# A build-time schedule is re-packed from both ends, nine steps are shifted, and weight transposes become steps

**Profiler page.** One profiled execution on the slowest core, in us unless ns is written; L12 is line 12 of the kernel. 1 busy time (PEld: TensorE's weight loads), 2 busy tenths in 40 slices (PEclk: granted clock), 3 DMA queues, 4 the chain that ended last, 5 costly groups with the idle time before them and its releaser, 6 DMA issues.

```text
span 1783.6 us, 24879 instructions
## 1 busy us (share of the span) xinstructions
PE 1583.1 (89%) x8400; PEld 753.0 (42%) x8400; DVE 1349.7 (76%) x2782; ACT 1015.8 (57%) x1939; POOL 674.3 (38%) x1027
## 2 busy tenths in 40 slices
PE   5658899999999999999999999989989988899983
PEld 2423332543454345424543454335333323457762
DVE  4168899689978987899799869987889952636770
ACT  1321466576757675767676667765766667134332
POOL 4111301104641453145314531443355354228882
PEclk7776899999999999999999989999999989989995
DMA  4271242042315321432153214321352010125336
GB/s 139 92 184 70 89 118 74 28 142 80 110 46 160 88 78 43 138 113 78 46 153 95 78 46 128 108 78 54 112 143 87 33 55 22 42 65 100 74 39 199
DMA packets 131732, 161.70 MB, mean 91 GB/s; under 512 B 18780, under 2 KB 98401, under 8 KB 131606
## 3 DMA queue, kind: packets, MB, share of 16 engines
q1 hardware_dynamic: 115734, 148.61, 27.8%
q0 software_dynamic: 13568, 7.31, 3.0%
q10 hardware_dynamic: 2304, 4.20, 0.6%
HBM read 103.36 MB, written 58.52 MB: 91 GB/s over the span
## 4 chain that ended last, share of the span: by engine, by line
PE 41%; DVE 22%; POOL 13%; ACT 7%; issue 6%; DMA 6%; SPq 4%; POOLq 0%; DVEq 0%; ACTq 0%
PE bank L1483 8%; DVE gmax L2078 7%; POOL t_d L1317 7%; PE bank L1452 7%; PE bank L1471 6%; PE bank L1407 6%; PE bank L1327 3%; DVE cmax L2016 3%; ACT prob L1834 3%; DMA kv_d<-lqkv 2%; PE bank L1520 2%; PE bank L1399 2%; DVE ls L2112 2%; PE bank L1510 1%; PE bank L1421 1%
## 5 line engine op out<-in xcount | busy, mean ns | idle before, releaser
L1834 ACT ACTIVATE prob<-bank 128x512 f32<-128x512 f32 x1024 | 576.7, 596 | 298.2 <-PE bank L1471 295.5
L2078 DVE TENSOR_REDUCE gmax<-bank 128x1 f32<-128x512 f32 x1024 | 659.4, 681 | 34.6 <-PE bank L1452 33.5
L1452 PE MATMUL bank<-k_stack,q_stack 96*128 96x512 bf16 x1024 | 396.2, 396 | 51.7 <-DVE gmax L2078 35.2
L1471 PE MATMUL bank<-q_stack,k_stack 99*128 99x512 bf16 x1024 | 387.7, 388 | 27.4 <-ACT prob L1834 22.9
L1483 PE MATMUL bank<-prob,v_tok 128*32 128x512 f32 x2048 | 279.5, 619 | 0.0
L1239 POOL TENSOR_TENSOR lprod<-ql_tok,kv_win 128x640 f32<-128x640 f32 x64 | 100.3, 1588 | 404.7 <-DMA ql_tok<-ql_d 397.1
L1452 PEld LDWEIGHTS bank<-k_stack,q_stack 96*128 96x128 bf16 x1024 | 100.7, 99 | 306.9 <-DVE gmax L2078 209.3
L1471 PEld LDWEIGHTS bank<-q_stack,k_stack 99*128 99x128 bf16 x1024 | 99.8, 99 | 191.5 <-ACT prob L1834 127.8
L1317 POOL DMA_INDIRECT t_d<-kv_win,token_e x80 | 129.2, 1614 | 53.7 <-DVE kv_win L2419 29.6
L1246 POOL TENSOR_TENSOR lprod<-ls,kv_win 128x640 f32<-128x640 f32 x64 | 82.3, 1306 | 155.9 <-DVE ls L2133 155.5
L1407 PE MATMUL bank<-cv_tok,cprob 128*128 128x129 f32 x960 | 125.1, 284 | 4.1 <-ACT cprob L1783 2.0
(11 more groups left out here) (276 smaller groups left out, 2460.9 us busy)
## 6 DMA issues: line engine op xcount, KB each, us to landing
kv_win<-kv_d SPq DMA_DIRECT2D x32, 1280.0 KB, 5.7
kv_d<-lqkv SPq DMA_DIRECT2D x64, 128.0 KB, 1.9
gparts_d<-cprob SPq DMA_DIRECT2D x24, 256.0 KB
gparts_d<-parts SPq DMA_DIRECT2D x24, 256.0 KB
q_stack<-gparts_d SPq DMA_DIRECT2D x32, 192.0 KB, 3.0
k_stack<-gparts_d SPq DMA_DIRECT2D x16, 384.0 KB, 5.1
rows_d<-rows SPq DMA_DIRECT2D x10, 528.0 KB
cprob<-rows_d SPq DMA_DIRECT2D x8, 660.0 KB, 4.7
```

The costliest lines, as they stand in the source:

```text
L1452: mm(max_ps[max_bank(n)][:, :], q_stack[quad][0:KROWS, h, i * P:(i + 1) * P], key_slot(b, quad)[0:KROWS, h, j * HN:(j + 1) * HN], start=Tr ...
L1471: mm(score_ps[n % 2][:, :], key_slot(b, quad)[0:KM, h, j * P:(j + 1) * P], q_stack[quad][0:KM, h, half * HN:(half + 1) * HN], start=True, ...
L1834: nc.scalar.activation(prob[:, g % 2, h, :], score_ps[n % 2][:, :], ACT.Exp).then_inc(exp_made, 1)
L2078: v.tensor_reduce(gmax[:, h, i, j:j + 1], max_ps[max_bank(n)][:, :], AX.X, ALU.max)\
```

**Old kernel.**

| | us |
|---|---|
| median of 3 runs | 1784.18 (1779.56 to 1786.01) |
| the profiled execution's own time | 1785.38 |
| its span | 1783.6 |
| TensorE (PE) busy | 1583.1 (89%) |
| VectorE (DVE) busy | 1349.7 (76%) |
| ScalarE (ACT) busy | 1015.8 (57%) |
| GpSimd (POOL) busy | 674.3 (38%) |
| chain that ended last: PE, DVE, POOL | 41%, 22%, 13% of the span |

**Task.**

```python
def conv(x):                                   # x: (8, 128, 1024)
    q, k, v = wq @ x + bq, wk @ x + bk, wv @ x + bv   # 16, 16, 128 channels
    return x + v @ softmax(q.T @ k, axis=-1).T
def hybrid(x):                                 # x: (8, 1024, 128) tokens
    g = global_mha(x, heads=8)                 # head width 16, 1024 x 1024 scores
    l = local_mha(x, heads=4, window=5)
    f = silu(concat(g, l) @ fus_w1.T + fus_b1) @ fus_w2.T + fus_b2
    x = layer_norm(x + f) * gn_g + gn_b
    h = silu(x @ ffn_w1.T + ffn_b1) @ ffn_w2.T + ffn_b2
    return layer_norm(x + h) * fn_g + fn_b
def moe(h):                                    # 8192 tokens, top 1 of 8 experts, capacity 1280
    e, p, pos = route(softmax(h @ gate_w + gate_b))
    return (relu(h[e] @ w1[e] + b1[e]) @ w2[e] + b2[e]) * p * (pos < 1280)
t = tokens(conv(x)); t = t + hybrid(ln(t)); t = t + moe(ln(t)); return t.T
```

**Change tried.** The list scheduler's plan becomes a first draft. It is packed again from its end (each part as late as it can be), then from its front in the order of those late starts, each part into the first gap of its engine that holds it. Then, for each of nine entries (step, batch, us), the sort key of that step's parts is moved, the plan is packed from the front by the keys, and justified again. Each transposed weight is a step of its own on TensorE and VectorE, and the products behind them are the step "fold"; the table gives the issue of the weight loads 15.0 + 2.5 us in place of 3.0 + 15.0. The second half's stats_t waits in the plan for the first half's norm_t. The three lists of step names are cut.

```diff
@@ -111,7 +111,9 @@
 PARTS = {
     "score_tile": [("pe", 0.22, 0.22), ("act", 0.54, 0.1)],
     "pv_group": [("pe", 1.0, 0.25)],
-    "weights": [("sp", 3.0, 15.0), ("pe", 8.0, 0.2), ("dve", 8.0, 0.2), ("act", 0.1, 0.2)],
+    "weights": [("sp", 15.0, 2.5)],
+    "weight": [("pe", 0.25, 0.3), ("dve", 0.25, 0.1)],
+    "fold": [("pe", 1.6, 0.3), ("dve", 2.0, 0.2), ("act", 0.1, 0.2)],
     "o_copy": [("act", 0.55, 0.2)],
     "max_tile": [("pe", 0.22, 0.22), ("dve", 0.6, 0.1)],
     "guard": [("dve", 1.3, 0.1), ("pe", 0.11, 0.3)],
@@ -191,10 +193,68 @@
 GUARD_LANDS = 7.0
 STACKS_LAND = 9.0
 
+FIRST_WEIGHTS, WEIGHTS = 3, 20
+SHIFTS = [
+    ("end_norm_u", 3, -6.0), ("stats_u", 6, -25.0), ("x_tokens", 1, 12.0), ("end_ranks", 7, 25.0),
+    ("a_channels", 1, -3.0), ("conv_guard", 6, 3.0), ("conv_guard", 7, -6.0), ("end_o_tokens", 7, 12.0),
+    ("logits", 5, -3.0),
+]
+
 KEEP_OVER = 0.6
 KEEP_SHARE = 0.75
 KEEP_TAKES = 0.22
 KEEP_AT_END = 40
+
+
+def first_gap(starts, ends, at, time):
+
+    n, end = 0, len(ends)
+    while n < end:
+        mid = (n + end) // 2
+        if ends[mid] <= at + 1e-9:
+            n = mid + 1
+        else:
+            end = mid
+    while n < len(starts) and starts[n] < at + time - 1e-9:
+        at = max(at, ends[n])
+        n += 1
+    return n, at
+
+
+def packed(parts, waits, order, backwards):
+
+    taken, at = {}, [0.0] * len(parts)
+    for k in order:
+        engine, time, arrives = parts[k][:3]
+        if backwards:
+            t = arrives + max([at[x] + parts[x][1] for x in waits[k]], default=0.0)
+        else:
+            t = max([at[x] + parts[x][1] + parts[x][2] for x in waits[k]], default=0.0)
+        starts, ends = taken.setdefault(engine, ([], []))
+        n, t = first_gap(starts, ends, t, time)
+        starts.insert(n, t)
+        ends.insert(n, t + time)
+        at[k] = t
+    return at
+
+
+def justified(parts, before, opens, at):
+
+    span = max(t + p[1] + p[2] for t, p in zip(at, parts))
+    back = packed(parts, opens, sorted(range(len(parts)), key=lambda k: (-at[k] - parts[k][1], -k)), True)
+    late = [span - t - p[1] for t, p in zip(back, parts)]
+    return packed(parts, before, sorted(range(len(parts)), key=lambda k: (late[k], k)), False)
+
+
+def shifted(parts, before, opens, at, what, batch, us):
+
+    key = list(at)
+    for k, (_, _, _, (b, step), chain) in enumerate(parts):
+        if b == batch and what in (step[0], "chain " + chain):
+            key[k] += us
+        key[k] = max([key[k]] + [key[x] + 1e-6 for x in before[k]])
+    at = packed(parts, before, sorted(range(len(parts)), key=lambda k: (key[k], k)), False)
+    return justified(parts, before, opens, at)
 
 
 class Steps:
@@ -244,7 +304,7 @@
                 if engine == "pe":
                     part_of[n, "read"] = len(parts) + (1 if k + 1 < len(PARTS[step[0]]) else 0)
                 part_of[n, "end"] = len(parts)
-                parts.append((engine, time + BESIDES[engine], arrives, (ahead, step)))
+                parts.append((engine, time + BESIDES[engine], arrives, (ahead, step), chain))
                 early.append(EARLIER.get(chain, 0.0))
                 ready.append(from_)
                 before.append(b)
@@ -253,31 +313,37 @@
             way[k] += parts[k][1] + parts[k][2]
             for b in before[k]:
                 way[b] = max(way[b], way[k])
-        done, free, orders = {}, {}, {}
+        free, starts = {}, [0.0] * len(parts)
         opens, left = [[] for _ in parts], [len(b) for b in before]
         for k, b in enumerate(before):
             for x in b:
                 opens[x].append(k)
         todo = [k for k in range(len(parts)) if not left[k]]
         while todo:
-            at = {}
-            for k in todo:
-                at[k] = max([free.get(parts[k][0], 0.0), ready[k]] + [done[b] for b in before[k]])
+            at = {k: max([free.get(parts[k][0], 0.0), ready[k]]
+                         + [starts[b] + parts[b][1] + parts[b][2] for b in before[k]]) for k in todo}
             first = min(at.values())
             k = min((k for k in at if at[k] <= first + TOGETHER), key=lambda k: (-way[k] - early[k], k))
-            engine, time, arrives, step = parts[k]
-            gap = at[k] - free.get(engine, 0.0)
-            if engine == "pe" and self.keeps_on and step[1][0].startswith("end_") and gap > KEEP_OVER:
-                orders[engine].append((step[0], ("end_keep_on", int(gap * KEEP_SHARE / KEEP_TAKES))))
-            self.keeps_on |= step == self.keep_from
-            free[engine] = at[k] + time
-            done[k] = at[k] + time + arrives
-            orders.setdefault(engine, []).append(step)
+            free[parts[k][0]] = at[k] + parts[k][1]
+            starts[k] = at[k]
             todo.remove(k)
             for x in opens[k]:
                 left[x] -= 1
                 if not left[x]:
                     todo.append(x)
+        starts = justified(parts, before, opens, starts)
+        for what, batch, us in SHIFTS:
+            starts = shifted(parts, before, opens, starts, what, batch, us)
+        done = {k: starts[k] + parts[k][1] + parts[k][2] for k in range(len(parts))}
+        free, orders = {}, {}
+        for k in sorted(range(len(parts)), key=lambda k: (starts[k], k)):
+            engine, time, _, step, _ = parts[k]
+            gap = starts[k] - free.get(engine, 0.0)
+            if engine == "pe" and self.keeps_on and step[1][0].startswith("end_") and gap > KEEP_OVER:
+                orders[engine].append((step[0], ("end_keep_on", int(gap * KEEP_SHARE / KEEP_TAKES))))
+            self.keeps_on |= step == self.keep_from
+            free[engine] = starts[k] + time
+            orders.setdefault(engine, []).append(step)
         return orders
 
 
@@ -315,7 +381,7 @@
 
 
 def conv_exp(s, a, h, j, ps, *before):
-    s.add("head", a, ("conv_exp", h, j), (a, ("conv_guard",)), (a, ("weights",)), (a - 1, ("split_low", 1)),
+    s.add("head", a, ("conv_exp", h, j), (a, ("conv_guard",)), (a, ("fold",)), (a - 1, ("split_low", 1)),
           *before, banks=ps)
 
 
@@ -324,7 +390,7 @@
 
 
 def conv_norm(s, a, h):
-    s.add("head", a, ("stats_t", h), (a, ("conv_pv", HT * h + HT - 1)))
+    s.add("head", a, ("stats_t", h), (a, ("conv_pv", HT * h + HT - 1)), *([(a, ("norm_t", 0))] if h else []))
     s.add("head", a, ("norm_t", h), (a, ("stats_t", h)), (a - 1, ("keep",)))
 
 
@@ -501,6 +567,9 @@
     s = Steps()
     s.add("x", 0, ("load_x",))
     s.add("x", 0, ("weights",))
+    for i in range(FIRST_WEIGHTS, WEIGHTS):
+        s.add("x", 0, ("weight", i), (0, ("weights",)), banks=MAX_PS)
+    s.add("x", 0, ("fold",), (0, ("weight", WEIGHTS - 1)))
     head_a(s, 0, EARLY_PS)
     s.add("x", 1, ("load_x",), (0, ("conv_v", 1)))
     first_conv(s, 0, EARLY_PS)
@@ -913,6 +982,7 @@
 
         NAT = [("cqk", None, 2 * D), ("cv", wv, P), ("bias", None, len(BIAS_ROWS))]
         FIRST = len(NAT)
+        assert FIRST == FIRST_WEIGHTS
         NAT += [(f"g{i}", g_in_w[i * C:(i + 1) * C, :], P) for i in range(3)]
         NAT += [(f"l{i}", t_in_w[i * C:(i + 1) * C, :], P) for i in range(3)]
         NAT += [(f"f1{m}{k}", fus_w1[m * C:(m + 1) * C, k * C:(k + 1) * C], P) for m in range(2) for k in range(2)]
@@ -920,6 +990,7 @@
         NAT += [(f"n1{m}", ffn_w1[m * C:(m + 1) * C, :], P) for m in range(2)]
         NAT += [(f"n2{k}", ffn_w2[:, k * C:(k + 1) * C], P) for k in range(2)]
         NAT += [("b1", b1.rearrange("e (f p) -> (e f) p", p=P), E * FC)]
+        assert len(NAT) == WEIGHTS
         WO = {"g": len(NAT), "t": len(NAT) + 1}
         f1T = [hid[:, k, 0:2 * C] for k in range(2)]
         TARGET = {"cqk": cqkT[:, :], "cv": cvw[:, :]}
@@ -1339,10 +1410,11 @@
                 transpose_weight(i)
             pe.wait_ge(weights_used, FIRST)
 
-            def weights(b):
+            def weight(b, i):
                 pe.wait_ge(weights_in, (WEIGHT_LOADS - FIRST_LOADS) * 16)
-                for i in range(FIRST, len(NAT)):
-                    transpose_weight(i)
+                transpose_weight(i)
+
+            def fold(b):
                 n = len(NAT)
 
                 pe.wait_ge(weights_used, n)
@@ -1966,9 +2038,10 @@
             for i in range(FIRST):
                 copy_weight(i)
 
-            def weights(b):
-                for i in range(FIRST, len(NAT)):
-                    copy_weight(i)
+            def weight(b, i):
+                copy_weight(i)
+
+            def fold(b):
                 n = len(NAT)
                 for k, w in enumerate((fgT, flT)):
                     dve.wait_ge(weights_filled, n + 1 + k)
```

(6 more changed lines are left out.)

**Outcome.** The kernel now needs 1.6% less time.

The changed kernel takes 1756.42 us (median of 7 runs, 1752.54 to 1757.58) against 1784.67 us (8 runs, 1779.56 to 1787.07): a ratio of 0.9841, 95% interval 0.9825 to 0.9857. The profiled execution took 1758.22 us, its span is 1756.5 us.

The account below looks back on a forecast made before the run. The prediction held that no single engine bounds the kernel throughout, but the order in which each engine walks its steps. Middle 7 + weights 4 + key stacks 5 + end 4 = 20 us off 1784 gave 1764 us, range 1742 to 1790.

Parts of the forecast that it names:

- the term for the transposed weights: In the front, transposes split into single steps and planned against a longer issue time were to fill holes: 4 us.
- the term for the middle: TensorE busy 188.70 of 200 us; a new order wins perhaps a tenth of the idle time over 1,200 us, some 7 us.
- The front: From 50 to 250 us: an earlier order of splits and stacks halves the 11.3 us key-stack wait, 5 us, besides weights.
- The end: From 1450 us: work pulled out to where VectorE waits, worth perhaps 4 us.
- The expert stage: Behind the end, TensorE waits 32.6 us for stored tokens; not planned, so it stays as it was.
- The strongest way to the other side: Middle: without slack, late arrivals stall engines; TensorE idle share 5.7% to 7.5%, some 22 us more, giving 1797 us.

**Why the prediction was right in its direction and short in its sum.**

The prediction gave 1764 us with a range of 1742 to 1790; measured were 1756.42. Direction and range hold; 20 us were forecast and 28 came. That the sum came as near is in part luck: the term for the transposed weights brought next to nothing, and the term for the middle brought more than twice its size.

**The main cause.** The gain is the justification: the order of steps taken from a plan that is packed from its end, then from its front by the latest starts. With it alone, without the nine shifts, the kernel took 1754.29 us (0.9837 of before); without both, but with the single weight steps, 1781.25 us (0.9990). What it takes away is idle time of TensorE: 24.0 of the 25.4 us between the profiled executions of these two kernels. Up to the end of batch 0's scores TensorE was idle for 75.4 us before and 67.1 after the whole change; from there to the end of batch 7's, 75.5 and 61.4. In waits, the maxima stood 35.2 us for VectorE's reductions and now 21.6, the first maxima 11.3 us for the key stacks and now 5.1.

**The middle was the step that failed, by its size.** The prediction held that little can be won where TensorE is busy for 188.70 of 200 us, and took a tenth of the idle time of 1,200 us, 7 us; it gave no reason for the tenth. From the end of batch 0's scores (346.1 to 340.1 us, 6.0 us won) to the 960th of the 1,024 exponentiations, near 1450 us (1446.4 to 1425.1, 21.3 us won), the traces give 15.3 us; to the end of batch 7's scores it is 19.7 us. In this longer stretch the idle time fell by 14.1 of 75.5 us, nearly a fifth, and with the justification alone it was 60.5 us against 77.4 without. Eight batches repeat the same small waits, and the order mended about half of the commonest: between 250 and 1450 us TensorE waited 47 times for VectorE's reductions without the justification, 22.9 us in all, and with it 23 times, 11.6 us. (Its wait for the exponentiations did not fall there: 15.0 and 16.5 us.) That this gain is made in the middle itself was shown: with the justified order only for the steps of the first 300 us, the kernel took 1777.35 us, and TensorE's idle time fell up to the end of batch 0's scores (66.6 us) but not behind it (77.9 us).

**Weights: forecast 4 us, measured none that can be told.** The transposes, split into single steps, were to fill holes. Single weight steps without the justification gave 0.9990 (0.9975 to 1.0005), and the whole change with the block put back 0.9843 against 0.9841. The 17 transposes still wait 8.88 us for the loads and then run in one row for 5.32 us, as before (8.14 and 5.01). In the traces the first score matmuls of the convolution start at 54.12 and 54.58 us in the two kernels with the block and at 52.48 to 53.51 us in the six with single steps, so about 1 us was won there.

**The front: forecast 5 us from the key stacks, measured 6.2 us of that wait.** An earlier order of splits and stacks was to halve the wait of the first maxima. The mechanism was right in kind: the value products, which the prediction didn't name, used to stand between the query and key products and now come behind them, and the key stacks leave 6.2 us earlier (104.5 us in place of 110.7). The wait falls with the justification alone as well (to 4.1 us). The whole front, with the weights, was to win 9 us; the first maxima start 6.4 us earlier (118.9 to 112.5).

**The end: forecast 4 us, measured 7.4 us, but not by the way forecast.** Work was to be pulled out of the end, which the prediction began at 1450 us, to where VectorE waits. From the 960th exponentiation to the first matmul of the experts it took 131.0 us before and 123.6 after; from the end of batch 7's scores on, 65.6 and 62.6. But VectorE has as many instructions in this stretch as before (207 and 206) and is busy for longer (61.0 us and 55.0), and the granted clock there was 0.89 before and 0.95 after. With the justification alone the stretch took 125.9 us against 129.1 without, so 3.2 us are the order's as far as two executions show it. The expert stage, which the prediction left as it was, went from 206.2 to 207.8 us. Together that is 6.0 + 15.3 + 7.4 - 1.6 = 27.1 us, the difference of the two spans.

**The strongest way to the other side did not come.** The fear was that a plan without slack stalls an engine at each late arrival, at 1797 us, a time outside the prediction's own range. From 450 to 650 us TensorE's idle share fell from 5.7% to 4.4%, from batch 0 to batch 7 from 6.5% to 5.4%. The danger is real for other orders, though: with the signs of the nine shifts turned round the kernel took 1770.84 us, 16.5 us more than without shifts.

**The shifts**, on which the prediction set no price, brought nothing: 1756.42 us with them, 1754.29 without, intervals of the ratios overlapping (0.9825 to 0.9857 and 0.9812 to 0.9862). In the traces the two are alike up to batch 3 (856.4 and 856.7 us) and the shifted one ends batch 7's scores 5.5 us later, but this execution also had the lower clock from batch 3 to batch 6 (0.98 and 1.00), so that may not be the order's doing. The scheduler's own plan is 6 us shorter with the shifts; the chip did not follow that. One thing that the plan's fixed durations don't hold shows in the trace with the shifts, in batch 7's tail:

```profile
1473.60 2.38 POOL L1328 TENSOR_TENSOR a_old<-a_old,bc 128x1024 f32<-128x1024 f32 x1
1473.64 5.21 DVE L2331 SCALAR_TENSOR_TENSOR hid<-cprob 128x512 f32<-128x512 f32 x1
...
1475.92 2.37 POOL L1330 TENSOR_TENSOR t_old<-t_old,fnb_bc 128x1024 f32<-128x1024 f32 x1
```

This VectorE instruction lasted 5.21 us while two of GpSimd ran; the other seven of its line took 0.69 us each, and without the shifts all eight took that. Whether such meetings swallow the plan's 6 us was not tested.

What is not settled is which of the moved steps free VectorE in the middle. The one that was tried, the local attention placed 4 us later in the old order, made the kernel slower (1819.54 us, with 56.7 us of waiting for the reductions), so it is not that move alone; no other chain was tried by itself.

**What to carry to other kernels.**

Where engines walk fixed lists, an order that starts whatever can start first can let steps with slack stand ahead of urgent ones (that this is why it lost time here is argued, not shown). Sort by the latest start from a plan packed from the end, and let the rest fill gaps: here that won 27 us of 1781, from one call. A plan with a good table of durations can rank orders before a run: over eight kernels the chip's time less the plan's end stayed between 208.5 and 221.3 us, most of it the expert stage, which isn't in the plan (206.2 us before). Plans 15 us and more apart came out in the right order on the chip, and gains of some 6 us in the plan have to be measured. A small share of idle time in a stretch that repeats eight times can be worth more than it looks, while a loose front is won once.

**What the runs showed that was not expected.**

- The plan was followed nearly to the microsecond where the order was the list scheduler's or close to it (in one the front was justified, in one a chain was moved): four kernels between 1777.35 and 1819.54 us stood 220.1 to 221.3 us over their plans. The ones justified throughout stood only 208.5 to 216.6 us over theirs, so the chip gave more than the plan promised, up to 12 us, and this part has not been explained.
- Reversing nine small shifts cost 16.5 us, while the shifts as given gave nothing: in this one pair, changes to a good order did not act evenly to both sides.
- The granted clock hardly differs as a whole: 0.94 over the span before and after, and 0.99 in 450 to 650 us in both, so the gain is not one of the clock. In single stretches it does: from the end of batch 6's scores to the end of batch 7's it was 0.94 before and 0.99 after.
